# Graph attention in front of three transformer layers: both directions of a token tile as one softmax unit in two banks

## The edit

Both directions of a token tile are one unit of 128 x 640 scores, in two neighbouring PSUM banks; there are four units in a step. The buffers of scores are two double ones instead of three single ones. ScalarE instead of VectorE copies the nonzero flags and rounds the keys. VectorE forms the key products in two instructions instead of eight. The residual is put into the output's PSUM by a matmul with the identity ahead of the output matmuls, and ScalarE's Relu reads PSUM. The edge preparation is cut in two parts, and the lists of all engines are reordered.

```diff
-        AFFS = 3
-        NU = TILES * 2
+        AFFS = 2
+        NU = TILES
...
-        order = ([(f"aff{u}", aff_bank[u], "B") for u in range(4)] + [("xt0", 0, "F"), ("xt1", 1, "F"), ("nz", 2, "F")]
...
+        order = ([("aff0", 4, "B"), ("aff1", 5, "B"), ("xt0", 0, "F"), ("xt1", 1, "F"), ("nz", 2, "F"), ("aff2", 4, "B"),
+                  ("s0", 3, "F"), ("s1", 0, "F"), ("aff3", 5, "B"), ("q0", 1, "F"), ("q1", 2, "F"), ("q2", 3, "F"),
+                  ("q3", 0, "F"), ("k", 1, "F")]
+                 + [(f"wt{i}", (2, 3, 0, 1)[i % 4], "B") for i in range(2 * G)]
+                 + [("out", 4, "B"), ("v0", 2, "F"), ("v1", 3, "F"), ("back", 5, "B")])
...
# TensorE, scores
-                for c in range(C):
...
+                for d in range(2):
+                    for c in range(C):
+                        t, at = slice(u * P, (u + 1) * P), c * HC * NK
+                        mm = mm3(pe, out[:, d, at:at + HC * NK], q_hi[:, d * C + c, t], q_lo[:, d * C + c, t],
+                                 kbd_hi[:, u // BT, d * C + c], kbd_lo[:, u // BT, d * C + c], True, True)
...
# TensorE, output
+                out, done = kind.take(pe, "out")
+                for c in range(C):
+                    pe.matmul(out[:, c], ident[:], outp[:, c], start=True, stop=False, skip_group_check=True)
                     for b in range(2):
                         for d in range(2):
                             for gg in range(2):
                                 g = 2 * c + gg
...
# TensorE, step
-                for u in range(4):
+                for u in range(2):
                     scores(kind, n, u)
                 x_features(kind, n + 1)
                 nonzero(kind, n + 1)
-                scores(kind, n, 4)
+                scores(kind, n, 2)
                 self_features(kind, n + 1)
-                for u in range(5, NU):
-                    scores(kind, n, u)
+                scores(kind, n, 3)
...
# VectorE, keys
                 for b in range(2):
-                    for i in range(2 * C):
-                        last = v.tensor_tensor(kbd[:, b, i].rearrange("p (h m) -> p h m", h=HC),
-                                               k_f[:, i, b].unsqueeze(1).to_broadcast([P, HC, NK]),
-                                               sel8[:].unsqueeze(2).to_broadcast([P, HC, NK]), ALU.mult)
+                    last = v.tensor_tensor(kbd[:, b].rearrange("p i (h m) -> p i h m", h=HC),
+                                           k_f[:, :, b].unsqueeze(2).to_broadcast([P, 2 * C, HC, NK]),
+                                           sel8[:].unsqueeze(1).unsqueeze(3).to_broadcast([P, 2 * C, HC, NK]), ALU.mult)
                 last.then_inc(st_chain, 1)
-                dve.wait_ge(st_chain, n + 1)
-                v.tensor_copy(kbd_hi[:], kbd[:]).then_inc(kbd_split, 1)
+
+            def keys_rest(n):
                 dve.wait_ge(kbd_split, 2 * n + 1)
                 v.tensor_tensor(kbd_lo[:], kbd[:], kbd_hi[:].bitcast(F32), ALU.subtract).then_inc(kbd_split, 1)
...
# VectorE, step
+                biased_scores(kind, n, 0)
+                biased_scores(kind, n, 1)
+                row_sums(n + 1)
+                denominators(n, 0)
+                biased_scores(kind, n, 2)
+                dve.wait_ge(kept, n + 1)
+                self_features(kind, n + 1)
+                denominators(n, 1)
+                biased_scores(kind, n, 3)
+                denominators(n, 2)
+                edge_kept(n + 1)
+                denominators(n, 3)
+                edge_bias(n + 1)
                 keys(kind, n + 1)
-                add_output(kind, n)
+                keys_rest(n + 1)
                 values(kind, n + 1)
                 add_x(kind, n)
...
# ScalarE
+            def flags(kind, n):
+                src, done = kind.full(act, "nz")
+                if not isinstance(n, int) or n > 0:
+                    act.wait_ge(s_ready, C * n)
+                a.copy(nzb[:], src[:]).then_inc(done, 1)
+
+            def round_keys(n):
+                act.wait_ge(st_chain, n + 1)
+                a.copy(kbd_hi[:], kbd[:]).then_inc(kbd_split, 1)
...
+                src, done = kind.full(act, "out")
+                for c in range(C):
+                    last = a.activation(outp[:, c], src[:, c], ACT.Relu, bias=bout[:, c:c + 1])
...
# ScalarE, step
                 copy_x(n + 1)
                 keep_self(kind, n)
+                x_features(kind, n + 1)
                 exp(n, 0)
-                x_features(kind, n + 1)
-                for u in range(1, 5):
-                    exp(n, u)
+                flags(kind, n + 1)
+                exp(n, 1)
                 self_features(kind, n + 1)
-                exp(n, 5)
-                exp(n, 6)
+                exp(n, 2)
                 query(kind, n + 1, 0)
-                exp(n, 7)
-                for i in range(1, 2 * C):
+                query(kind, n + 1, 1)
+                exp(n, 3)
+                for i in range(2, 2 * C):
                     query(kind, n + 1, i)
+                round_keys(n + 1)
                 output(kind, n)
```

More of the change, by code:

```diff
@@ L115, in sem @@
             return ctx.enter_context(nc.semaphore("g_" + name))
-        bank = [ctx.enter_context(nc.psum_tensor(f"g_bank{i}", [P, 512], F32)) for i in range(8)]
+        bank = ([ctx.enter_context(nc.psum_tensor(f"g_bank{i}", [P, 512], F32)) for i in range(4)]
+                + [ctx.enter_context(nc.psum_tensor(f"g_duo{i}", [P, 2, 512], F32)) for i in range(2)])
         NW = 7
-        AFFS = 3
-        NU = TILES * 2
+        AFFS = 2
+        NU = TILES
         w_hi = sb("w_hi", [P, NW, C, D], F32R)
@@ L124, in graph_layer @@
         w_raw = sb("w_raw", [P, 2, C, D])
-        wq_self = sb("wq_self", [P, C, D])
         ada_w = sb("ada_w", [P, C, 6 * D])
@@ L145, in graph_layer @@
         vb = sb("vb", [P, TILES * 2 * NK])
-        keep = sb("keep", [P, TILES * 2, NK])
-        shift = sb("shift", [P, TILES * 2, NK])
+        keep = sb("keep", [P, TILES, 2, NK])
+        shift = sb("shift", [P, TILES, 2, NK])
         neg = sb("neg", [P, TILES * 2 * NK])
@@ L157, in graph_layer @@
         outp = sb("outp", [P, C, T])
+        wq_self = outp[:, :, 0:D]
         s_hi = sb("s_hi", [P, C, T], F32R)
@@ L168, in graph_layer @@
         vbd = sb("vbd", [GR, 2, 2, G, GH * DH])
[L169 to L172, removed]
+        aff = sb("aff", [P, AFFS, 2, H, NK])
+        e = sb("e", [P, NU, 2, H, NK])
+        mx = sb("mx", [P, AFFS, 2, H])
+        den = sb("den", [P, NU, 2, H])
         wt = sb("wt", [GR, 2, G, T])
@@ L190, in graph_layer @@
         prep_chain, soft_chain, st_chain, set_chain = sem("prep_chain"), sem("soft_chain"), sem("st_chain"), sem("set_chain")
-        aff_bank = [4 + u % 4 for u in range(NU)]
-        order = ([(f"aff{u}", aff_bank[u], "B") for u in range(4)] + [("xt0", 0, "F"), ("xt1", 1, "F"), ("nz", 2, "F")]
[L196 to L201, removed]
+        order = ([("aff0", 4, "B"), ("aff1", 5, "B"), ("xt0", 0, "F"), ("xt1", 1, "F"), ("nz", 2, "F"), ("aff2", 4, "B"),
[3 more added lines that the diff above has]
+                 + [("out", 4, "B"), ("v0", 2, "F"), ("v1", 3, "F"), ("back", 5, "B")])
+        start_ = Banks([x[:2] for x in order if x[2] == "F"], {i: 0 for i in range(6)})
         loop_ = Banks([x[:2] for x in order], start_.after(1))
         end_ = Banks([x[:2] for x in order if x[2] == "B"], loop_.after(PAIRS - 1))
-        full = [sem(f"full{i}") for i in range(8)]
-        free = [sem(f"free{i}") for i in range(8)]
+        full = [sem(f"full{i}") for i in range(6)]
+        free = [sem(f"free{i}") for i in range(6)]
         class Kind:
@@ L231, in graph_layer @@
         START, END = Kind(start_, 0), Kind(end_, 0)
-        MODS = (4, 5, 4)
+        mods = [bank[4][:, i] for i in (0, 1, 0)]
+        cond_bank = bank[5][:, 1]
         def pair_loop(eng, start, step, end):
@@ L244, in _ @@
         def _(sp):
-            for dst, src in ((cond[:], "cond"), (wq_self[:], "wq_self"), (ident[:], "ident"), (gbias[:], "gbias"),
+            for dst, src in ((cond[:], "cond"), (wq_self, "wq_self"), (ident[:], "ident"), (gbias[:], "gbias"),
                              (lab[:], "lab"), (sel8[:], "sel8"), (sel80[:], "sel80"), (ada_b[:], "ada_b"),
@@ L289, in modulation @@
                 if layer == 2:
-                    END.read(pe, f"aff{NU - 4}")
+                    END.read(pe, "aff2")
                 rhs = cond_silu if layer == 1 else cond
@@ L295, in modulation @@
                         for c in range(C):
-                            mm = pe.matmul(bank[MODS[layer]][:, at:at + B], ada_w[:, c, o], rhs[:, c, :],
+                            mm = pe.matmul(mods[layer][:, at:at + B], ada_w[:, c, o], rhs[:, c, :],
                                            start=(c == 0), stop=(c == C - 1))
@@ L378, in output @@
                         for i in range(TILES):
-                            src = e[:, i * 2 + d, g * GH:(g + 1) * GH].rearrange("p h m -> p (h m)")
```

(99 more changed lines are left out.)

7 lines of the change are left out of this document (removed).

## The program it belongs to

```python
def _gat_attention(self_feat, cond_adj, label_bias, Wq, bq, Wk, bk, Wout, bout):
    kv = self_feat[:, :20]
    qh = (self_feat @ Wq.T + bq).reshape(B, N, 16, 16)
    kh = (kv @ Wk.T + bk).reshape(B, 20, 16, 16)
    aff = jnp.einsum('bnhd,bmhd->bnhm', qh, kh) * (1.0 / np.sqrt(16))
    aff = jnp.where(cond_adj[:, :, None, :] > 0, aff, NEG) + label_bias[:, :, None, :]
    w = jax.nn.softmax(aff, axis=-1)
    out_t = jnp.einsum('bnhm,bmf->bnhf', w, kv)
    return (jnp.einsum('bnhf,hgf->bnhg', out_t, Wout) + bout.reshape(16, 16)).reshape(B, N, 256)

row_zero = v.sum(-1) == 0
q_exp = jnp.where(row_zero[..., None], 0.0, q[:, None, :])
self_feat = jnp.concatenate([v, q_exp], axis=-1) @ W_self.T + b_self
output = self_feat
for d in range(2):
    A = (adj_f if d == 0 else jnp.swapaxes(adj_f, 1, 2))[:, :, :20, :]
    output = output + _gat_attention(self_feat, A.sum(-1), A @ w_bias + b_bias, Wq[d], bq[d], Wk[d], bk[d], Wout[d], bout[d])
return v + jax.nn.relu(output)
```

## The kernel as it stood

| what | before |
|---|---|
| profiled execution | 2122.78 us, span 2121.0 us |
| VectorE busy, whole span | 1445.7 us, 68% |
| TensorE busy, whole span | 1859.7 us, 88% |
| stretch 200 to 250 us: TensorE, VectorE, ScalarE, GpSimd busy | 36.07, 44.64, 25.46, 28.37 us |
| same stretch, granted TensorE clock | 0.86 |
| score product, bias, maximum, denominator, reciprocal (128x320), mean of one | 460, 776, 486, 471, 253 ns |
| copy of the flags, rounding of the keys, residual add, mean of one | 690, 827, 692 ns |
| key product (128x160), eight in a row | 2.22 us |
| score matmuls at 238 us, start to start | 0.21 us |
| ScalarE copy of 128x1024 | 1.05 us |

### Its profile

The page is one execution under the profiler, slowest core; times in us unless marked ns, Lnnn a source line. Parts: engine busy times, 40 slices in busy tenths (PEclk is TensorE's granted clock), DMA queues, the critical chain, the costliest instruction groups (busy, mean ns, idle before and its releaser), DMA issues.

```text
span 2121.0 us, 40217 instructions
## 1 busy us (share of the span) xinstructions
PE 1859.7 (88%) x13144; PEld 1370.0 (65%) x13144; DVE 1445.7 (68%) x2804; ACT 1033.2 (49%) x1592; POOL 816.9 (39%) x743
## 2 busy tenths in 40 slices
PE   7777777537999999999979999998997999999996
PEld 6666666425666666666656666666665666666664
DVE  6888988666666676666766676666766676666721
ACT  2444554102565545645455545654454545655463
POOL 2556644202333343333423344333432343333432
PEclk8788888657999999999999999999999999999998
DMA  4100010165542355423542255423553355423600
GB/s 141 72 27 27 27 44 0 59 65 62 62 52 34 39 61 61 54 44 42 84 78 34 35 61 61 59 33 47 62 61 66 42 61 61 53 33 37 109 13 20
DMA packets 100648, 110.39 MB, mean 52 GB/s; under 512 B 13528, under 2 KB 91368, under 8 KB 100328
## 3 DMA queue, kind: packets, MB, share of 16 engines
q1 hardware_dynamic: 98824, 107.96, 34.4%
q10 hardware_dynamic: 1760, 1.59, 0.7%
HBM read 28.09 MB, written 4.24 MB: 15 GB/s over the span
## 4 chain that ended last, share of the span: by engine, by line
PE 52%; DVE 14%; issue 7%; ACT 4%; DMA 1%; DVEq 1%; SPq 0%; ACTq 0%; POOL 0%; POOLq 0%
PE t_lin L1043 7%; PE t_lin L1047 6%; PE t_lin L1044 6%; DVE t_mx L1441 6%; PE t_avb L1137 6%; PE t_scb L1099 5%; PE t_lin L1184 4%; PE t_scb L1126 4%; PE t_lin L1190 3%; PE t_lin L1185 3%; ACT t_prob L1644 2%; PE t_lin L1063 2%; DVE t_h L1409 2%; PE t_lin L1147 1%; PE t_lin L97 1%
## 5 line engine op out<-in xcount | busy, mean ns | idle before, releaser
L1644 ACT ACTIVATE t_prob<-t_scb 128x1024 f32<-128x1024 f32 x384 | 377.5, 1036 | 317.3 <-PE t_scb L1126 316.7
L1441 DVE TENSOR_REDUCE t_mx<-t_scb 128x4 f32<-128x1024 f32 x384 | 451.1, 1216 | 113.6 <-PE t_scb L1099 113.6
L1696 POOL TENSOR_TENSOR t_g_lo<-t_gl,t_g_hi 128x512 fp32r<-128x512 f32 x192 | 247.0, 1286 | 445.1 <-ACT t_gl L1630 445.1
L1629 ACT ACTIVATE t_g_hi<-t_lin,t_bias 128x512 fp32r<-128x512 f32 x192 | 132.0, 687 | 463.5 <-PE t_lin L1047 463.5
L1696 POOL TENSOR_TENSOR t_h_lo<-t_h,t_h_hi 128x512 fp32r<-128x512 f32 x144 | 189.6, 1335 | 430.2 <-DVE t_h_hi L1395 270.8
L1043 PE MATMUL t_lin<-t_h_hi,t_w_hi 128*128 128x512 f32 x576 | 246.7, 428 | 6.8 <-DVE t_h_hi L1400 2.5
L1044 PE MATMUL t_lin<-t_h_hi,t_w_lo 128*128 128x512 f32 x576 | 229.5, 398 | 0.0
L1137 PE MATMUL t_avb<-t_prob,t_vaug 128*32 128x256 f32 x3072 | 206.4, 386 | 1.2 <-ACT t_oe L1648 1.2
L1099 PE MATMUL t_scb<-t_kp,t_qp 49*128 49x256 f32 x1536 | 159.6, 320 | 48.8 <-DVE t_mx L1441 25.5
L1099 PEld LDWEIGHTS t_scb<-t_kp,t_qp 49*128 49x128 f32 x1536 | 110.6, 194 | 126.9 <-issue 59.0
L1184 PE MATMUL t_lin<-t_g_hi,t_w_hi 128*128 128x512 f32 x384 | 170.9, 445 | 23.1 <-DVE t_h L1409 23.1
(11 more groups left out here) (179 smaller groups left out, 3633.9 us busy)
## 6 DMA issues: line engine op xcount, KB each, us to landing
t_qp<-t_qk_hi SPq DMA_DIRECT2D x188, 128.0 KB
t_kp<-t_qk_hi SPq DMA_DIRECT2D x188, 128.0 KB
t_qp<-t_qk_lo SPq DMA_DIRECT2D x94, 128.0 KB
t_kp<-t_qk_lo SPq DMA_DIRECT2D x94, 128.0 KB
g_adj<-in_adj SPq DMA_DIRECT2D x8, 880.0 KB, 4.5
t_prob<-in_tw SPq DMA_DIRECT2D x24, 256.0 KB, 3.2
xres<-in_x SPq DMA_DIRECT2D x8, 512.0 KB, 5.1
out_x<-xres SPq DMA_DIRECT2D x8, 512.0 KB, 3.2
```

The costliest lines, as they stand in the source:

```text
L1441: v.tensor_reduce(mx[:, b, :, p], scb[u % SC][:].rearrange("p s (i k) -> p s i k", i=BT), AX_X, ALU.max).then_inc(mx_free, 1)
L1644: a.activation(prob[:, r:r + SIDES], scb[u % SC][:], ACT.Exp).then_inc(exped, 1)
L1696: g.tensor_tensor(lo, src, hi.bitcast(F32), ALU.subtract).then_inc(done, 1)
```

## A guess before measuring

The prediction took the loop through all engines, not VectorE's sum of work, to bound the step. Seven steps at +2 to +4 us, less some 3 in the last pair, gave +10 to +25: 2160 us, range 2115 to 2195.

## On the chip

Change in run time: +3.0%.

The changed kernel took 2188.32 us (median of four runs, 2184.42 to 2195.86). The kernel before, with a fourth run added, stands at 2146.87 us (2123.84 to 2167.83). The ratio to the kernel before is 1.030, with a 95% interval of 1.0249 to 1.0351: slower, where the sum of the prediction had 10 to 25 us and the span grew by 63.5. The ratio leaves out the slow executions of the kernel before, such as those at 2167 us; in the runs beside the experiments these have 2156 to 2168 us at a TensorE clock of 0.917 to 0.921 over the span, its others 2119 to 2141 us at 0.928 to 0.938, and all four of the changed kernel 0.911 to 0.919.

A forecast was written before the change was run, and what follows sets the result against it.

The forecast's parts named there:

- The loop through the engines sets the step, not VectorE's sum: Graph part: the loop through all engines sets the step's time, although VectorE's work falls by about 7 us a step.
- First half, +1 us: First score product to end of self features: flags reach TensorE about 1.8 us later, twelve score matmuls follow; +1 us.
- The copies end about 1.3 us later: Second half of a step: ScalarE rounds the keys, about 1.3 us, before the transposed-weight copies, which end that much later.
- the saving of TensorE's wait for their bank, 1.17 us: Second half: TensorE saves its 1.17 us wait for the key bank, but the rounding takes its place.
- Identity matmuls, +0.9 us: Second half: the identity matmuls stand behind the weight copies and add about 0.9 us to the output block.
- The first score unit, priced at 0.7 us: End of the second half: the first score unit takes 0.7 us more.
- The clock: Strongest opposing case: clock rises sooner, waits shrink, VectorE's relief shows as 4 us a step; ends near 2125 us.
- The last pair, −3 us: The last pair has no loop through the engines, so some 3 us come off the sum there.

## Looking back

### Why the prediction was right in direction and wrong in size

The main cause of the 63.5 us: ScalarE rounds the keys ahead of its copies of the transposed weights, and so cannot start them before VectorE's key products. TensorE, which needs those copies, waits 2.42 us, and does the work around the wait at half clock (from 245.4 to 259.0 us in the step shown; the granted clock below is the share of 2.4 GHz that it had). Put alone into the kernel before, this one move gives a ratio of 1.0306; moved behind the copies in the changed kernel it gives back 40 us (2188.3 to 2148.3). The identity matmuls are the second cause: taken out alone, with the residual added by VectorE again, they give back 26 us (2188.3 to 2162.1). With both undone the time is that of the kernel before, 1.0001 (0.9959 to 1.0044). The two alone recover 66 us and together 62, so they overlap a little.

The prices hold for their surroundings only. With the rounding ahead of the copies and the residual on VectorE, the changed kernel takes 2162.1 us and the kernel before 2192.6. The rest of the change, which is worth nothing with both undone, makes the rounding about 30 us cheaper (ratios of 1.0149 and 1.0306): four of its six steps take 48 us at a granted clock of 0.82, where five of six take 54.6 at 0.75 in the kernel before. That the rounding alone there costs as much as the whole change does not make the identity matmuls free.

The forecast was 2160 us, most likely within 2% of the kernel before, from 10 to 25 us of added time. The slower outcome that came had a chance of 0.15. The range of 2115 to 2195 holds the measured 2188 only because it was widened for the spread of the kernel before, 2127 to 2167; the sum would not have reached it.

A step was to cost 2 to 4 us more; six took 53.0 us on the mean against 44.5, 8.4 more. In one of 54.6 us the added time is 1.0 us to the end of the self features, 4.8 more to the end of the last weight copy, and 4.5 from there to the next first score product.

- **The loop through the engines sets the step, not VectorE's sum.** Right. VectorE was busy 39.3 of 44.4 us. The forecast took 7 us of work from it, and 6.1 to 7.6 went (its price of 2.9 us for a score unit is too high, the five means sum to 2.45, but only the difference entered). With both costs undone VectorE does 5.5 us less than before and a step takes 44.37 us against 44.36, with waits for TensorE and ScalarE in the place of the work. The likely slip for a reader is to see 89% busy and to call it the bound. What the relief is worth without the double units was not run.
- **First half, +1 us.** Right in number, and only half right in cause. From the first score product to the end of the self features it is 16.2 us (213.53 to 229.73), as forecast, against 15.2, and TensorE's wait for the flags grew from 2.75 to 4.47 us. But with both costs undone the same order, with the same wait of 4.47 us, has 15.0 us (233.83 to 248.79): there the clock rose in the middle of the self features (granted 0.79 over their five microseconds), in the changed kernel near their end (0.52). So the double units and the new order took nothing by themselves.
- **The copies end about 1.3 us later.** This step failed; they end 4.8 us later (25.2 us behind the self features, against 20.5). It counted the rounding's own 1.26 us and left the wait in front of it out. Before, three of the eight copies ran ahead of the key biases (219.65 us), and VectorE's key products ran beside the others:

```profile
218.01 1.55 ACT L719 COPY g_wt<-g_bank 80x512 f32<-80x512 f32 x3 [1.72 <-PE g_bank L380]
```

In the changed kernel all eight stand behind a chain: key biases at 246.83, products to 248.87, rounding to 250.16, first copy at 250.07. ScalarE was idle for 6.38 us ahead of the rounding. The key biases came 17.1 us behind the self features, no earlier than before (16.9), which was forecast; but the saving of TensorE's wait for their bank, 1.17 us, did not come either: it was 1.08 us. Part of the chain is VectorE's own order: TensorE had the keys ready at 243.7 us, and VectorE, busy with the edge preparation until 246.8, came to them 3.1 us later. Key products ahead of the second part of that preparation are a remedy that was not run.
- **Identity matmuls, +0.9 us.** Too small; the whole output block grew by 4.1 us. The two identity matmuls take 1.05 us each at the full clock, 2.1 us a step; the rest is the first of them (2.0 us) and a part of the output matmuls behind it at half clock. The 0.9 is what the rate of the output matmuls gives, 0.23 us for 256 columns; but those write 64 partitions, and the identity writes 128, at 0.52 us for 256 columns. The Trainium skill, FP8 and Floating Point Precision, section TensorE Precision Notes, says that true FP32 takes four passes through the array; four passes of 512 columns at 2.4 GHz are an estimate of 0.85 us, and the trace's 1.05 lies a little above it. The Trainium skill, TensorEngine Tiling (Array Packing), section Performance Considerations, lists a left side of at most 64 columns as a case for 2x column tiling; the factor of 2.2 between the two agrees with that, though no run here changed the width alone. The first score unit, priced at 0.7 us, took 0.4: from the start of the transposes back to tokens to the first score product it is 2.38 us against 2.00.
- **The clock.** Not in the sum as a cost, but for the slow spacing in the first half; it was named as a way to a gain. In the kernel before, the tail runs at a granted 1.00 from end to end; in the changed kernel the stretch from 246.87 to 268.87 us has 0.72. Its steps are from 51.2 us at 0.80 to 54.6 at 0.72, with the same instructions, and 13 matmuls a step put into the waits took 21 us off although they compute nothing that is used. In the changed kernel the clock had fallen before the long wait, at 245.4 us, and what made it fall there stays open. With the rounding alone in the kernel before it fell in the wait of 3.39 us: four transposes took 0.64 us ahead of it and 16 took 3.63 behind it, where the kernel before has 20 in 2.38. The Trainium skill, TensorE: Matmul & The Clock Gate, section Loop structure matters more than you think, says that matmuls with a long wait for a transfer between them run cold; here the wait is for another engine's copy, and the trace of the rounding alone agrees.
- **The last pair, −3 us.** It did not come. From the addition of the seventh pair to that of the last it took 36.3 us (427.35 to 463.61) against 34.6 before, 1.7 more; with the identity matmuls kept and the rounding moved 35.6, with both undone 34.4.
- **The start** was in no term. The first row sums come 5.0 us later than before (61.50 against 56.51), of which 2.2 is their new place behind two double units; what the other 2.8 is was not taken apart. With both costs undone they come at 61.66 us too, and the time is that of the kernel before.

### What to carry to other kernels

When work goes from a busy engine to an idle one, look at what stands behind it in the idle engine's list: an instruction that waits for a late producer holds back everything in that list, here eight copies, four of them with their inputs ready. Look also at what keeps the producer late, here VectorE's own list. Price a move by when its input is ready, and only then by its length. Where TensorE will wait in the new order, read the granted clock of the stretches ahead of the wait and behind it: with the rounding alone in the kernel before, the steps with the longer half clock were 6.1 us longer, more than the wait of 3.39.

### What the runs showed of the hardware

- The same step of the same kernel has more than one length in one execution, by the level of TensorE's clock in its stretches: about 48 or 53.8 us with the residual back on VectorE, 46.9 or 49.7 with the rounding behind the copies, 51.3 or 54.6 in the changed kernel. In the profiled executions of the kernel before and with both costs undone, the five steps measured behind the first all took 44.3 to 44.4 us.
- Added work made the kernel faster: 13 matmuls of 128x512 in each step's waits, with results that are not read, took the time from 2188.3 to 2167.6 us.
- An FP32 matmul with the 128x128 identity over 512 columns took 1.05 us from start to start at the full clock and 2.0 us at half clock; an FP32 output matmul onto 64 partitions took 0.23 us for 256 columns at the full clock.
- The profile recorded each of these FP32 matmuls twice, and each FP32 transpose once: 16 output matmuls of the program stand as x32.
